# LSTM state of a graph network laid out with two batches innermost, each pair of batches a chain of its own

**Profiler page.** How to read it: one execution, slowest core, us unless ns; L and a number is a source line. 1 busy time by engine, 2 the same in 40 slices (tenths; PEclk the granted TensorE clock), 3 DMA queues, 4 the chain that set the end, 5 groups by cost and what they waited for, 6 DMA issues and landing times. The chain is left out here.

```text
span 1565.5 us, 25727 instructions
## 1 busy us (share of the span) xinstructions
PE 1384.6 (88%) x8096; PEld 1228.0 (78%) x8096; DVE 897.4 (57%) x2586; ACT 580.0 (37%) x1079; POOL 283.1 (18%) x333
## 2 busy tenths in 40 slices
PE   5799999996979979989979297757999999999997
PEld 3688889894859969869869276645999999999997
DVE  6713443434466766766767754974555565565553
ACT  2211112020265356456366133212444444444442
POOL 0053243313010110110100321440111111111001
PEclk9899999998799989989999588856999999999998
DMA  6010000002000000000000300004232222222310
GB/s 173 0 35 21 7 20 13 13 0 83 4 1 1 1 0 0 0 0 0 0 1 1 103 1 0 1 0 95 54 70 58 57 64 67 57 64 57 69 35 14
DMA packets 39353, 48.45 MB, mean 31 GB/s; under 512 B 5494, under 2 KB 23420, under 8 KB 39036
## 3 DMA queue, kind: packets, MB, share of 16 engines
q1 hardware_dynamic: 39292, 47.69, 12.2%
HBM read 18.31 MB, written 4.19 MB: 14 GB/s over the span
## 5 line engine op out<-in xcount | busy, mean ns | idle before, releaser
L1818 PEld LDWEIGHTS t_banks<-t_v,t_prob 128*128 128x128 f32 x2048 | 269.5, 192 | 21.9
L1704 DVE CUSTOM_DVE_ANT_0 t_masked<-t_banks,t_mask 128x512 f32<-128x512 f32 x256 | 176.2, 690 | 135.9 <-PE t_banks L1788 135.9
L1818 PE MATMUL t_banks<-t_v,t_prob 128*128 128x33 f32 x2048 | 250.4, 267 | 0.0
L1643 ACT ACTIVATE t_prob<-t_banks 128x512 f32<-128x512 f32 x256 | 153.1, 598 | 187.0 <-PE t_banks L1807 186.9
L876 ACT ACTIVATE d_gates<-d_banks,d_gate_bias 128x256 f32<-128x256 f32 (+2 forms) x312 | 158.9, 566 | 27.8 <-PE d_banks L98 23.2
L96 PE MATMUL d_banks<-d_h_split,d_wih_split 128*128 128x256 f32 (+2 forms) x312 | 105.9, 339 | 23.1 <-DVE d_h_split L927 18.4
L1805 PE MATMUL t_banks<-t_stack 98*128 98x512 f32 x256 | 117.3, 458 | 0.3 <-ACT t_stack L1670 0.3
L134 POOL TENSOR_SCALAR ln_var_eps<-ln_mean_var 128x4 f32<-128x4 f32 x48 | 12.9, 269 | 511.5 <-DVE ln_mean_var L126 511.5
L98 PE MATMUL d_banks<-d_h_split,d_wih_split 128*128 128x256 f32 (+2 forms) x312 | 103.9, 333 | 0.0
L97 PE MATMUL d_banks<-d_h_split,d_wih_split 128*128 128x256 f32 (+2 forms) x312 | 103.7, 332 | 0.0
L1788 PE MATMUL t_banks<-t_stack 96*128 96x512 f32 x256 | 103.3, 406 | 0.0
(11 more groups left out here) (347 smaller groups left out, 3365.8 us busy)
## 6 DMA issues: line engine op xcount, KB each, us to landing
t_stack<-t_qk SPq DMA_DIRECT2D x192, 128.0 KB, 2.4
x_all<-in_x SPq DMA_DIRECT2D x16, 256.0 KB, 5.1
xt<-in_xT SPq DMA_DIRECT2D x16, 256.0 KB, 2.6
out<-x_all SPq DMA_DIRECT2D x16, 256.0 KB, 2.3
s_adjt<-in_adjT SPq DMA_DIRECT2D x1, 1024.0 KB, 5.9
s_adj<-in_adj SPq DMA_DIRECT2D x1, 1024.0 KB, 8.1
d_at<-in_adjT SPq DMA_DIRECT2D x1, 1024.0 KB, 5.3
d_wih<-in_WihT SPq DMA_DIRECT2D x1, 1024.0 KB, 5.2
```

Source lines behind the costliest of these rows:

```text
L1643: act.activation(prob[:, m % 4, c], ps[:, T + t % 2], ACT.Exp, scale=-1.0).then_inc(exp_done.sem, 1)
L1704: dve.tensor_tensor_reduce(masked[:, t % 2], ps[:, S + t % 2], mask[:, c], 1.0, -BIG, ALU.add, ALU.min, low[:, m % 4, c:c + 1]).then_inc(m ...
L1818: last = pe.matmul(ps[:, O + m % 2, q * (DH + 1):(q + 1) * (DH + 1)], prob[:, m % 4, c, q * P:(q + 1) * P], v_w[:, j, c, h], start=c == 0, ...
```

**Timings so far.**

| what | value |
|---|---|
| median of 3 runs | 1566.33 us (1566.16 to 1567.53) |
| profiled execution, its time | 1567.29 us |
| profiled execution, span of the trace | 1565.5 us |
| TensorE matmul, busy | 1384.6 us, 88% |
| VectorE / ScalarE / GpSimd, busy | 897.4 / 580.0 / 283.1 us |
| granted TensorE clock, mean | 0.93 |
| tanh of a gate of 128x512, mean | 689 ns |
| tanh of a state of 128x512, mean | 630 ns |
| TensorE waiting for a state written by L927, 350 to 900 us | 18.4 us in 10 waits |
| TensorE waiting for a unit converted by L716, same window | 16.7 us in 8 waits |

**Task.**

```python
h = relu(einsum('ts,bsh->bth', adj, x @ Wg0 + bg0))
h = relu(einsum('ts,bsh->bth', adj, h @ Wg1 + bg1))
for p in range(1, 5):
    nw = T // p                                   # T = 512
    wins = h[:, :nw * p, :].reshape(B * nw, p, Hd)
    last = lstm_last(Wih[p-1], Whh[p-1], bih[p-1], bhh[p-1], wins)   # p steps, zero start
    h = h.at[:, arange(nw) * p + (p - 1), :].set(last.reshape(B, nw, Hd))
x = layernorm(x + h)
```

**Modification.** The state's layout becomes (pair of batches, node, batch of the pair). A chunk covers all windows of a pair where p > 1, and half the windows of a pair where p = 1; its number of columns stays. Output units 14 and 15 move behind the start of layer 1, unit 16 of the next group moves from chunk 0 to chunk 6, and the transposes of the first two batches are whole after chunk K - 2.

```diff
-    steps = [(1, 0, q, N // GB, "igo") for q in range(GB)]
+    steps = [(1, 0, q, N // 2, "igo") for q in range(GB)]
-        steps += [(p, s, q, N // p // 2, ...) for s in range(p) for q in range(2)]
+        steps += [(p, s, q, N // p, ...) for s in range(p) for q in range(2)]
 def windows(tile, k):
-    first = q * p * w + s
-    return tile[:, first:first + p * (w - 1) + 1:p]
+    if p == 1:
+        return tile[:, q // 2, q % 2 * w:(q % 2 + 1) * w]
+    return tile[:, q, s:s + p * (w - 1) + 1:p]
 def flat(tile, k):
-    return tile[:, 0:columns(k)].rearrange("p (w b) -> p w b", b=GB)
+    return tile[:, 0:columns(k)].rearrange("p (w b) -> p w b", b=2)
 def columns(k):
-    return LSTM[k][3] * GB
+    return LSTM[k][3] * 2
-        UNITS_AT = {0: 0, 8: 1, 10: 2, 12: 3, 14: 4, 16: 5, 18: 6, 20: 7}
+        UNITS_AT = {6: 0, 8: 1, 10: 2, 12: 3, 14: 4, 16: 5, 18: 6, 20: 7}
-                act.activation(h_s[:, 0, :, b], bank, ACT.Relu).then_inc(conv_hi.sem, 1)
+                act.activation(h_s[:, 0, b // 2, :, b % 2], bank, ACT.Relu).then_inc(conv_hi.sem, 1)
-                ins = dve.scalar_tensor_tensor(h_s[:, 1, :, b], bank, 0.0, f(h_s[:, 0, :, b]), ALU.max, ALU.subtract)
+                pair = h_s[:, :, b // 2, :, b % 2]
+                ins = dve.scalar_tensor_tensor(pair[:, 1], bank, 0.0, f(pair[:, 0]), ALU.max, ALU.subtract)
-        h_s = sb("d_h_split", [P, 2, N, GB], F32R)
+        h_s = sb("d_h_split", [P, 2, GB // 2, N, 2], F32R)
 # TensorE; ScalarE and VectorE take their conversions of the units in the same order
-                for b in range(GB):
+                for b in range(2):
                     unit(pe, g, OUT_STAGE + b)
                 for k in range(K):
+                    if k < GB - 2:
+                        unit(pe, g, OUT_STAGE + k + 2)
-                    if k == 0:
-                        wait(pe, conv_lo, g, OUT_STAGE + GB - 1)
-                    elif p > 1 and s == 0:
+                    if p == 1:
+                        wait(pe, conv_lo, g, OUT_STAGE + q // 2 * 2 + 1)
+                    elif s == 0:
                         wait(pe, h2_lo, g, 2 * q + 1 if p == 2 else k - 2)
 ...
-                def turn(b, half):
-                    for c in (2 * half, 2 * half + 1):
-                        ...
-                wait(pe, h2_lo, g, K - 2)
-                for b in range(2):
-                    turn(b, 0)
-                if ahead:
-                    for u in TAIL[0]:
-                        unit(pe, g, 4 * GB + u)
-                wait(pe, h2_lo, g, K - 1)
-                for b in range(GB):
-                    if b >= 2:
-                        turn(b, 0)
-                    turn(b, 1).then_inc(turned.sem, 1)
-                    if ahead and b:
+                for b in range(GB):
+                    if b % 2 == 0:
+                        wait(pe, h2_lo, g, K - 2 + b // 2)
+                    for c in range(C):
+                        cols = slice(c * P, (c + 1) * P)
+                        for h in range(2):
+                            last = pe.matmul(ps[:, b, cols], h_s[:, h, b // 2, cols, b % 2], ident_r[:], ...)
+                    last.then_inc(turned.sem, 1)
+                    if ahead:
                         for u in TAIL[b]:
                             unit(pe, g, 4 * GB + u)
```

More of the change, by code:

```diff
@@ L581, in lstm_steps @@
 def lstm_steps():
-    steps = [(1, 0, q, N // GB, "igo") for q in range(GB)]
+    steps = [(1, 0, q, N // 2, "igo") for q in range(GB)]
     for p in range(2, SKIPS + 1):
-        steps += [(p, s, q, N // p // 2, "igfo" if s else "igo") for s in range(p) for q in range(2)]
+        steps += [(p, s, q, N // p, "igfo" if s else "igo") for s in range(p) for q in range(2)]
     return steps
@@ L885, in body @@
             def body(g, ahead):
-                for b in range(GB):
+                for b in range(2):
                     unit_hi(act, g, OUT_STAGE + b)
                 for k in range(K):
+                    if k < GB - 2:
+                        unit_hi(act, g, OUT_STAGE + k + 2)
                     if k >= GB:
@@ L935, in body @@
                     gk = gates[:, k % 2]
+                    if k < GB - 2:
+                        unit_lo(dve, g, OUT_STAGE + k + 2)
                     if k >= GB:
@@ L1013, in body @@
                                      ).then_inc(gate_ready.sem, 1)
-                def turn(b, half):
-                    for c in (2 * half, 2 * half + 1):
+                for b in range(GB):
+                    if b % 2 == 0:
+                        wait(pe, h2_lo, g, K - 2 + b // 2)
+                    for c in range(C):
                         cols = slice(c * P, (c + 1) * P)
                         for h in range(2):
-                            last = pe.matmul(ps[:, b, cols], h_s[:, h, cols, b], ident_r[:], start=h == 0, stop=h == 1)
-                    return last
-                wait(pe, h2_lo, g, K - 2)
-                for b in range(2):
-                    turn(b, 0)
-                if ahead:
-                    for u in TAIL[0]:
-                        unit(pe, g, 4 * GB + u)
-                wait(pe, h2_lo, g, K - 1)
-                for b in range(GB):
-                    if b >= 2:
-                        turn(b, 0)
-                    turn(b, 1).then_inc(turned.sem, 1)
-                    if ahead and b:
+                            last = pe.matmul(ps[:, b, cols], h_s[:, h, b // 2, cols, b % 2], ident_r[:], start=h == 0, stop=h == 1)
+                    last.then_inc(turned.sem, 1)
+                    if ahead:
                         for u in TAIL[b]:
```

**Predicted.** TensorE was taken as nearly always at work inside a layer, losing time only at seams between groups of four batches. Savings of 10 + 9 + 1 = 20 us gave 1546 us, range 1533 to 1560.

**Effect.** The kernel now needs 5.0% more time.

The kernel after took 1645.62 us (1645.13 to 1646.13, 4 runs) against 1566.93 us (1566.16 to 1568.37, 4 runs): ratio 1.0501, 95% interval [1.0483, 1.0519], 78.7 us slower. The forecast was 1546 us.

What follows compares the result with a forecast made beforehand.

Steps and rivals of the forecast that it cites:

- 1 us in the last normalisation: Last group of four batches: its normalisation starts 1 us sooner, counted as 1 us saved.
- strongest way to slower: Layers 2 to 4: 8-byte runs slow about 600 matmuls by 0.05 us each, 30 us, ending at 1576 us; slower 0.08.
- The 10 us for the 8-byte step: Three inner seams between groups: transposes count 3 us and faster conversions 0.5 us, 3.5 x 3, about 10 us.
- 0.134 us off each transpose: Transposes at a seam: dense-rate weight loads save about 0.134 us each, 4.3 us per 32; VectorE's normalisation limits it to 3.
- The 9 us for layer 1's earlier start: Layer 1 starts after the third output unit, about 7 us earlier; net 2 us in three groups, 3 in the last.
- the moved unit: Output unit of the next group, twelve matmuls: its 2.8 us come back inside layer 2, where TensorE has no gap.
- The wait ahead of layer 2's second chunk: TensorE's wait of 2.14 us before layer 2's second chunk was said to stay.
- the stretch at half clock: Half-clock stretch behind the 4.42 us wait: may shrink less or more than forecast; left to the range.

**Why the prediction was wrong.**

The prediction forecast 1546 us, 20 us faster: 10 us for state accesses at a step of 8 instead of 16 bytes, 9 us for an earlier start of layer 1, 1 us in the last normalisation. It measured 1645.6 us, 78.7 us slower.

**The cause of the outcome.** The moving operand of a matmul is the one that streams through TensorE, here the state, while the weights stay. In every pattern tried, reading it cost about 1.8 ns for each 16-byte line that it touches. With four batches innermost, one node of all four batches is exactly one line, so the every-p-th-node reads of layers 2 to 4 filled each line that they touched: 512 columns are 128 lines, and a matmul started every 0.23 us. With two batches innermost such a read uses half of each line: 512 columns are 256 lines, 0.453 us. At 340 columns the pace went from 0.153 to 0.300 us and at 256 from 0.115 to 0.233. Layer 1 and the cell state, which are read densely, kept 0.23 us at 512 columns in the same trace. With these reads made dense in the kernel after and nothing else touched (the LSTM results are then not the reference's), the time was 1545.0 us instead of 1645.6; with only these reads cut into runs of 8 bytes in the kernel before, 1663.9 us instead of 1566.6. That the price goes by lines and not by runs was shown twice in the kernel before: runs of 16 bytes shifted by 8 bytes, over two lines each, took 1660.7 us, and single words at a step of 8 bytes, two to a line, 1663.3 us.

**The step that failed.** The prediction's sum put the cost of the moving operand's new pattern at nothing. It named the danger only as its strongest way to slower, "about 600 matmuls of layers 2 to 4 each 0.05 us longer", 30 us against the 20, and gave slower a chance of 0.08. The mechanism was the one that happened, but it stood outside the sum, and its size was off: the matmuls are 198 a group, 792 in all, and each is 0.118 to 0.224 us longer, 119 us in all, of which 100.6 reached the end. A hint of the size lay in numbers already read. Transposes whose weights were loaded at a 16-byte step used one word of each line, and took 1.86 / 8 = 0.23 us for 128 lines, the same as a dense matmul of 512 columns, also 128 lines. If a price by lines held for both operands, which no number of the kernel before showed, twice the lines would be twice the time for every matmul of 512, 340 or 256 columns in layers 2 to 4.

**The 10 us for the 8-byte step.** Right in its sum, with parts that differed. The transposes' weight load fell from 326 to 197 ns, the ScalarE conversion from 1,085 to 632 ns and VectorE's from 1,077 to 688. At the first seam, the step from one group of batches to the next, it is 21.3 us from the first transpose to the third output unit instead of 25.6 (21.5 with dense reads), 4.3 us where 3.5 was forecast. The prediction took 0.134 us off each transpose, the whole drop of the load's duration. But loads overlap, and eight transposes fell only from 1.86 to 1.05 us, 0.10 us each, 3.2 us for 32. Another 1.2 us came from the wait for the conversion ahead of the third output unit, which fell from 4.42 to 3.20 us.

The Trainium skill, "SBUF — State Buffer" (Specifications), asks for two hits per 16-byte line for full bandwidth. The traces agree for these weight loads and writes, which at two words a line run at nearly their dense time (192, 600 and 690 ns). They do not for TensorE's moving operand: at two words a line it ran at half its rate, at four words at the full one, and the measurement decides. The prediction applied the rule to the first kind of access and did not ask what it would mean for the second. One price by lines would fit both, though no run isolates this. By estimate, a load of 128 words at an 8-byte step touches 64 lines, 64 x 1.8 ns = 0.12 us, about what a dense transpose takes here anyway. Eight of those last 1.09 us in the kernel before, against 1.05 us for eight at the 8-byte step in the kernel after:

```profile
1400.68 1.09 PE L1830 MATMUL t_banks<-t_ident_r,t_x_split 128*128 128x128 f32 x8
```

**The 9 us for layer 1's earlier start.** Right in its total, in part by luck. At the first seam layer 1 began 1.9 us after the third output unit's start instead of 9.0, and with dense reads the second chunk of layer 2 began 17.5 us after that unit (545.98 to 563.51) instead of 23.2 (552.58 to 575.80). That is 5.7 us, of which the moved unit takes back 2.8: 2.9 us net where 2 was forecast. The wait ahead of layer 2's second chunk stayed, as forecast, at 2.15 us with dense reads.

TensorE's clock made most of this gain. The prediction had named the stretch at half clock, but left it to its range. In the kernel before, the unit of the next group that stood ahead of layer 1 ran mostly at the lower level (granted 0.50 from 556.90 to 560.50, behind idle stretches of 4.42 and 0.57 us) and took 4.6 us, from 556.93 to the start of layer 1 at 561.56. In its new place it runs at the full clock and takes 2.8. So 1.8 of the 2.9 us is clock. In the first group, where that unit ran at full clock in both kernels, the stretch from the third output unit to the transposes shrank by only 0.5 us. In the second and third groups it shrank by 3.2 and 3.1, where 2 was forecast for each of the three, and in the last by 2.6, where 3 was forecast. First the kernel before, then the kernel after with dense reads:

```profile
556.93 0.79 PE L96 MATMUL d_banks<-d_at_split,d_x_split 128*128 128x512 f32 x1 [0.57 <-DVE d_h_split L716]
...
575.80 0.49 PE L96 MATMUL d_banks<-d_h_split,d_wih_split 128*128 128x512 f32 x1 [2.14 <-DVE d_h_split L927]
```

```profile
545.98 0.80 PE L96 MATMUL d_banks<-d_ax_split,d_wg_split 128*128 128x512 f32 x1 [3.20 <-DVE d_h_split L724]
...
563.51 0.50 PE L96 MATMUL d_banks<-d_h_split,d_wih_split 128*128 128x512 f32 x1 [2.15 <-DVE d_h_split L937]
```

**The sum.** Without the cost of the reads the change gains 21.6 us, ratio 0.9866 [0.985, 0.9883], where 20 was forecast. No run isolates how this divides between layout and order. The traces of before and of after with dense reads show where the time went: 4.1, 4.1 and 3.0 us at the three seams (10 forecast in all), 0.5, 3.2, 3.1 and 2.6 us from the third output unit to the transposes (9 forecast), and 2.1 us from the last group's first transpose to the first transpose of the next stage (1 forecast). The profiled run with dense reads was the fastest of its four, so these add up to a little more than the medians differ by.

**What to carry to other kernels.**

A layout is priced by every reader, and first by the engine that sets the pace. Beside the columns of a matmul, count the 16-byte lines that its moving read touches. Here a line cost what four columns cost at full clock, so an operand of 4-byte values with two words in each line, or with 16-byte runs that start 8 bytes off a line, went at half pace. One or three words a line were not tried. A gain from rare accesses (128 transposes) and a loss from common ones (792 matmuls) that come out of the same change of step have to be put in one sum.

**What the runs showed of the hardware.**

The moving read costs nearly one price for each line, in every pattern tried. For runs of 8 bytes at steps of 16, 24 and 32 bytes, 0.453 / 256, 0.300 / 170 and 0.233 / 128 are 1.77, 1.76 and 1.82 ns a line. Shifted runs and single words lie between these: the mean distance of their starts at 340 and 256 columns is 0.301 and 0.226 us for the runs and 0.305 and 0.228 for the words, which is 1.77 to 1.79 ns a line.

With half-filled lines it does not depend on TensorE's clock. In after, TensorE stood 1.26 us before 449.60; at a granted clock of 0.50 (452 to 454 us, the 1.2 GHz level) the starts were 0.45 us apart, and so they were at 1.00 (456 to 460 us, 2.4 GHz). Dense matmuls of 512 columns went at 0.43 us at the lower level (546.57, 547.00 with dense reads) and 0.23 at the higher. So the clock's level hardly matters to these matmuls, while it nearly doubles the time of the dense ones. Timeline of TensorE in after at the lower level, then the windows of after that hold the clocks (the value before the DMA share), then the dense ones at the lower level in the kernel with dense reads:

```profile
452.41 0.64 PE L96 MATMUL d_banks<-d_h_split,d_wih_split 128*128 128x512 f32 x1
452.86 0.63 PE L97 MATMUL d_banks<-d_h_split,d_wih_split 128*128 128x512 f32 x1
```

```profile
core 0: us, PE busy (x) PEld busy (x) DVE busy (x) ACT busy (x) POOL busy (x), PEclk, DMA share, GB/s
...
452.00:454.00 2.00, 1.95 (x5) 0.89 (x3) 1.93 (x5) 0.70 (x2) 0.00 (x0) 0.50 0.00 0
...
456.00:460.00 4.00, 4.00 (x10) 1.87 (x9) 2.02 (x4) 2.40 (x4) 0.00 (x0) 1.00 0.00 0
```

```profile
546.57 0.63 PE L97 MATMUL d_banks<-d_ax_split,d_wg_split 128*128 128x512 f32 x1
547.00 0.63 PE L98 MATMUL d_banks<-d_ax_split,d_wg_split 128*128 128x512 f32 x1
```
